# Second cross-attention of a two-layer decoder: keys and queries projected two batches ahead, maxima spread over the steps of a batch

**Profiler page.** One profiled execution on the slowest core, in us unless ns is written; L12 is line 12 of the kernel. 1 busy time (PEld: TensorE's weight loads), 2 busy tenths in 40 slices (PEclk: granted clock), 3 DMA queues, 4 the chain that ended last, 5 costly groups with the idle time before them and its releaser, 6 DMA issues. The chain is left out here.

```text
span 2831.9 us, 43328 instructions
## 1 busy us (share of the span) xinstructions
PE 2576.1 (91%) x13388; PEld 1790.0 (63%) x13388; DVE 1871.6 (66%) x3264; ACT 1325.4 (47%) x2183; POOL 1052.9 (37%) x643
## 2 busy tenths in 40 slices
PE   7769999999999999999999958858999999998797
PEld 6747777776767777777677746643445544543675
DVE  4576667776767667766767669977677667664312
ACT  0034545544444545544454435423665665665443
POOL 1015554455554555455555636603212211210211
PEclk6579999999999999999999969967999999999798
DMA  2020000000000000000000000005323323320000
GB/s 91 0 77 11 22 22 23 1 21 23 22 18 5 22 23 22 2 22 22 23 10 2 1 0 1 0 5 150 85 53 73 84 56 70 84 53 21 1 0 12
DMA packets 24528, 87.19 MB, mean 31 GB/s; under 512 B 8203, under 2 KB 10696, under 8 KB 23640
## 3 DMA queue, kind: packets, MB, share of 16 engines
q1 hardware_dynamic: 23920, 84.98, 11.6%
q10 hardware_dynamic: 432, 0.07, 0.0%
HBM read 48.61 MB, written 0.82 MB: 17 GB/s over the span
## 5 line engine op out<-in xcount | busy, mean ns | idle before, releaser
L795 POOL TENSOR_TENSOR acc<-acc,p 120x800 f32<-120x800 f32 (+1 forms) x320 | 607.9, 1900 | 585.0 <-ACT p L733 580.2
L647 PE MATMUL pvb<-p,ctxN 120*128 120x400 f32 (+1 forms) x1536 | 586.0, 503 | 11.1 <-issue 10.6
L862 DVE TENSOR_TENSOR p<-ring,krs 120x800 f32<-120x800 f32 (+1 forms) x384 | 379.1, 987 | 228.5 <-PE ring L637 218.2
L712 ACT ACTIVATE sq<-knb 121x512 f32<-121x512 f32 (+1 forms) x372 | 222.3, 597 | 588.9 <-PE knb L570 324.4
L1737 ACT ACTIVATE c_p<-c_ring 120x400 f32<-120x400 f32 (+1 forms) x768 | 344.6, 501 | 270.5 <-PE c_ring L1659 270.5
L733 ACT ACTIVATE p<-p,bias 120x800 f32<-120x800 f32 (+1 forms) x384 | 367.8, 958 | 150.1 <-DVE p L862 149.6
L647 PEld LDWEIGHTS pvb<-p,ctxN 120*128 120x128 f32 (+1 forms) x1536 | 289.4, 190 | 159.1 <-issue 14.9
L1849 DVE TENSOR_REDUCE c_mx<-c_aux 128x1 f32<-128x480 f32 (+3 forms) x624 | 358.2, 644 | 3.9 <-PE c_aux L1641 0.9
L635 PE MATMUL ring<-qp_high,ctx_high 128*120 128x400 f32 (+1 forms) x768 | 348.8, 454 | 5.3 <-DVE p L862 3.5
L1659 PE MATMUL c_ring<-c_qstack,c_kstack 97*120 97x400 f32 (+1 forms) x768 | 251.0, 408 | 23.7 <-ACT c_p L1737 16.1
L637 PE MATMUL ring<-qp_high,ctx_low 128*120 128x400 f32 (+1 forms) x768 | 265.9, 346 | 0.0
(11 more groups left out here) (249 smaller groups left out, 4059.9 us busy)
## 6 DMA issues: line engine op xcount, KB each, us to landing
c_kstack<-c_khigh SPq DMA_DIRECT2D x128, 180.5 KB, 3.8
ctx_in<-in_ctxT SPq DMA_DIRECT2D x16, 722.0 KB, 4.3
c_ctxT<-in_ctxT SPq DMA_DIRECT2D x16, 722.0 KB, 4.1
c_kstack<-c_klow SPq DMA_DIRECT2D x64, 180.5 KB, 3.8
ctxN<-in_ctxN SPq DMA_DIRECT2D x16, 720.0 KB
w_up<-in_w_up SPq DMA_DIRECT2D x2, 2048.0 KB
w_down<-in_w_down SPq DMA_DIRECT2D x1, 2048.0 KB
w_down<-in_w_down SPq DMA_DIRECT2D x1, 1024.0 KB
```

The costliest lines, as they stand in the source:

```text
L647: t = pe.matmul(pvb[:, a, 0:4 * L], ctxN[u][0:rows(c), c, :], p[s % 4][0:rows(c), a * 4 * L:(a + 1) * 4 * L], start=(c == 0), stop=(c == C ...
L795: pool.tensor_tensor(acc[half][0:r, :], acc[half][0:r, :], p[s % 4][0:r, :], ALU.add).then_inc(s_acc, 1)
L862: dve.tensor_tensor(p[s % 4][0:r, :].rearrange("p (a h l) -> p a h l", a=2, h=4), ring[0:r, 2 * (i % 2):2 * (i % 2) + 2, 0:4 * L].rearrang ...
```

**Old kernel.**

| what | value |
|---|---|
| time, median of three runs | 2833.78 us |
| the profiled execution: its time, its span | 2833.85 us, 2831.9 us |
| TensorE matmuls busy, of the span | 2576.1 us (91%) |
| VectorE busy | 1871.6 us (66%) |
| ScalarE busy | 1325.4 us (47%) |
| GpSimd busy | 1052.9 us (37%) |
| reductions of the maxima, line 1849, 624 | 358.2 us, mean 644 ns |
| exponentials, line 1737, 768 | 344.6 us, mean 501 ns |
| scores, line 1659, 768 matmuls | 251.0 us, mean 408 ns |

**Reference program.**

```python
q = jnp.einsum('btf,hfd->bhtd', x_to, Wq) + bq[None, :, None, :]
k = jnp.einsum('bsf,hfd->bhsd', x_from, Wk) + bk[None, :, None, :]
v = jnp.einsum('bsf,hfd->bhsd', x_from, Wv) + bv[None, :, None, :]
scores = jnp.einsum('bhtd,bhsd->bhts', q, k) / jnp.sqrt(jnp.float32(DH))
attn = jax.nn.softmax(scores, axis=-1)
out = jnp.einsum('bhts,bhsd->bhtd', attn, v)
concat = jnp.transpose(out, (0, 2, 1, 3)).reshape(out.shape[0], out.shape[2], H * DH)
return concat @ Wo.T + bo
```

**Patch.** Keys and queries of batch b+2, instead of b+1, are projected during batch b, in steps 10 to 14. `k16` and `q16` are doubled, so that the maxima of batch b+1 can begin in step 0 of batch b. They are spread over steps 0 to 21. Values stay one batch ahead, in steps 3, 7 and 8; the tail is in steps 4 to 6; `TURN` moves from step 21 to step 22. Ahead of the loop, the keys and queries of batches 0 and 1 are projected. `narrow` (the bf16 copy of the keys) is done in thirds, and GpSimd's work is cut in two: `spread_queries` for b+2, `stack_queries` for b+1. The bank of a unit follows from its number in the whole order, and its count of semaphore steps is one everywhere.

```diff
-        k16 = n.sb("c1_k16", [D, S], BF16)
+        k16 = [n.sb(f"c1_k16_{u}", [D, S], BF16) for u in range(2)]
...
-        q16 = n.sb("c1_q16", [D, HEADS * L], BF16)
+        q16 = [n.sb(f"c1_q16_{u}", [D, HEADS * L], BF16) for u in range(2)]
...
-        plan = {0: [0], 1: [1], 2: [2, 3], 3: [4, 5], 4: [6, TURN_SUMS], 5: [LAST_V, TURN_CAT], 6: [OUT], 21: [TURN]}
-        FIRST, AFTER = 6, 20
-        for i in range(3 * TILES):
-            plan.setdefault(FIRST + i * (AFTER - FIRST) // (3 * TILES), []).append(MAXIMA + i)
-        first_plan = [i for i in range(UNITS) if i not in TAIL]
+        plan = {3: [VALUES[0]], 4: [TURN_SUMS], 5: [TURN_CAT], 6: [OUT], 7: [VALUES[1]], 8: [VALUES[2]],
+                10: [KEYS[0]], 11: [KEYS[1]], 12: [KEYS[2]], 13: [QALL], 14: [QT], 22: [TURN]}
+        spread = [2, 2, 2, 1, 2, 2, 2, 1, 1, 2, 1, 1, 1, 1, 2, 2, 2, 2, 3, 3, 3, 1]
+        at = 0
+        for s_, m_ in enumerate(spread):
+            plan[s_] = plan.get(s_, []) + MAXIMA[at:at + m_]
+            at += m_
+        steady = [w for s_ in range(NS) for w in plan.get(s_, [])]
+        first = [(-2, w) for w in FAR] + [(-1, w) for w in MAXIMA[:12]] + [(-1, w) for w in FAR + VALUES] + \
+                [(-1, w) for w in MAXIMA[12:] + [TURN]]
...
-            batch(0, 0, 1, tail=False)
-            with eng.Fori(0, (B - 2) // 2) as i:
+            batch(0, 0, 2, tail=False)
+            with eng.Fori(0, (B - 4) // 2) as i:
                 batch(2 * i + 1, 1, i + 2)
-                batch(2 * i + 2, 0, i + 2)
-            batch(B - 1, 1, 0, prep=False)
+                batch(2 * i + 2, 0, i + 3)
+            batch(B - 3, 1, B // 2)
+            batch(B - 2, 0, 0, far=False)
+            batch(B - 1, 1, 0, prep=False, far=False)
...
-                    if prep and s < 3:
-                        keep_high(b, s)
-                    if prep and s == 2:
+                    for i in range(3):
+                        if far and KEYS[i] in plan.get(s, []):
+                            keep_high(b, i)
+                        if far and KEYS[i] in plan.get(s - 1, []):
+                            narrow(b, u, i)
+                    if far and QT in plan.get(s, []):
                         keep_high_queries(b)
-                        narrow(b)
```

More of the change, by code:

```diff
@@ L1515, in cross_attention_1 @@
         s_half = n.sem("c1_s_half")
[L1519 to L1522, removed]
+        KEYS = [("k", i) for i in range(3)]
+        QALL, QT, TURN = ("qa", 0), ("qt", 0), ("turn", 0)
+        VALUES = [("v", i) for i in range(3)]
+        TURN_SUMS, TURN_CAT, OUT = ("ts", 0), ("tc", 0), ("out", 0)
         TAIL = [TURN_SUMS, TURN_CAT, OUT]
[L1525 to L1535, removed]
-        plan = {0: [0], 1: [1], 2: [2, 3], 3: [4, 5], 4: [6, TURN_SUMS], 5: [LAST_V, TURN_CAT], 6: [OUT], 21: [TURN]}
-        FIRST, AFTER = 6, 20
-        for i in range(3 * TILES):
-            plan.setdefault(FIRST + i * (AFTER - FIRST) // (3 * TILES), []).append(MAXIMA + i)
-        first_plan = [i for i in range(UNITS) if i not in TAIL]
+        FAR = KEYS + [QALL, QT]
@@ new lines, in cross_attention_1 @@
+        MAXIMA = [("m", i) for i in range(3 * TILES)]
+        LAST_MAX = MAXIMA[-1]
+        plan = {3: [VALUES[0]], 4: [TURN_SUMS], 5: [TURN_CAT], 6: [OUT], 7: [VALUES[1]], 8: [VALUES[2]],
[5 more added lines that the diff above has]
+            at += m_
@@ new lines, in cross_attention_1, with held @@
+        steady = [w for s_ in range(NS) for w in plan.get(s_, [])]
+        first = [(-2, w) for w in FAR] + [(-1, w) for w in MAXIMA[:12]] + [(-1, w) for w in FAR + VALUES] + \
+                [(-1, w) for w in MAXIMA[12:] + [TURN]]
+        place = {w: i for i, w in enumerate(steady)}
+        early = {(b_, w): i for i, (b_, w) in enumerate(first)}
+        UNITS = len(steady)
+        def held(b):
+            return [w for w in steady if not (w in TAIL and b == 0 or w in FAR and b + 2 >= B
+                                              or w not in TAIL and b + 1 >= B)]
@@ L1544, in cross_attention_1, with number, bank_of @@
+        START = len(first) + len(held(0)) - UNITS
+        def number(b, w):
+            if not isinstance(b, int):
+                return UNITS * b + (START + place[w])
+            if b < 0:
+                return early[b, w]
+            return len(first) + sum(len(held(j)) for j in range(b)) + held(b).index(w)
+        def bank_of(b, w):
+            return (number(b, w) if isinstance(b, int) else START + place[w]) % SLOTS
         block = n.ctx.enter_context(nc.Block())
         def batches(eng, batch):
-            batch(0, 0, 1, tail=False)
@@ L1559, in _, with planned @@
+            batch(B - 2, 0, 0, far=False)
+            batch(B - 1, 1, 0, prep=False, far=False)
+        def planned(s, prep, far, tail):
+            for w in plan.get(s, []):
+                if tail if w in TAIL else far if w in FAR else prep:
+                    yield w
         @block.sync
@@ L1563, in load, with stack_keys @@
                   .then_inc(s_ctx[u], 16)
-            def stack_keys(b, u):
-                sp.wait_ge(s_ufree, unit(b - 1, QALL))
+            def stack_keys(j, u):
+                sp.wait_ge(s_ufree, number(j - 2, KEYS[2]) + 1)
+                if not (isinstance(j, int) and j < 2):
+                    sp.wait_ge(s_score, NS * (j - 1))
                 for g in range(4):
@@ L1571, in stack_keys, with send_row, load_after_values, batch @@
                                      src[32 * g:32 * g + 32, :].bitcast(F32)).then_inc(s_stack, 16)
-            def send_row(b, u):
-                sp.wait_ge(s_ufree, unit(b - 1, TURN) + 1)
+            def send_row(j, u):
+                sp.wait_ge(s_ufree, number(j - 1, TURN) + 1)
                 sp.dma_start(qstack[u][STACK:STACK + 1, :].bitcast(F32).rearrange("a (t p) -> a t p", t=TILES),
                              neg[:, :].bitcast(F32)).then_inc(s_row, 16)
+            def load_after_values(j, u):
+                sp.wait_ge(s_unit, number(j - 3, VALUES[2]) + 1)
+                load(j, u)
+            def batch(b, u, nth, prep=True, far=True, tail=True):
+                if prep:
+                    stack_keys(b + 1, 1 - u)
+                if prep and not (isinstance(b, int) and b + 3 >= B):
+                    load_after_values(b + 3, 1 - u)
+                if prep:
+                    send_row(b + 1, 1 - u)
             load(0, 0)
@@ L1581, in _ @@
             stack_keys(0, 0)
+            load_after_values(2, 0)
+            send_row(0, 0)
             for dst, src in ahead:
                 sp.dma_start(dst, src).then_inc(s_ahead, 16)
[L1584 to L1593, removed]
+            batches(sp, batch)
             sp.wait_ge(s_ahead, 16 * len(ahead))
@@ L1597, in _, with do @@
         def _(pe):
[L1598 to L1604, removed]
+            def do(b, u, w):
+                what, i = w
+                before, bank = number(b, w), bank_of(b, w)
+                if not (isinstance(b, int) and before < SLOTS):
                     pe.wait_ge(s_ufree, before + 1 - SLOTS)
-                bank = i % SLOTS
-                if i < 3:
+                if what == "k":
                     lo, hi = THIRDS[i]
                     t = pe.matmul(aux[:, bank, 0:hi - lo], k["wk2"][:, :], ctxT[u][:, lo:hi], start=True, stop=True)
-                elif i == QALL:
-                    tokens = xT[:, bass.ds((b + 1) * L, L)]
+                elif w == QALL:
+                    tokens = xT[:, bass.ds((b + 2) * L, L)]
                     for g in range(4):
@@ L1614, in do @@
                                       start=True, stop=True)
-                elif i == QT:
-                    t = pe.matmul(aux[:, bank, 0:L], k["wq2"][:, :], xT[:, bass.ds((b + 1) * L, L)],
+                elif w == QT:
+                    t = pe.matmul(aux[:, bank, 0:L], k["wq2"][:, :], xT[:, bass.ds((b + 2) * L, L)],
                                   start=True, stop=True)
-                elif i in VALUES:
+                elif what == "v":
                     for a in range(4):
-                        c = 4 * VALUES[i] + a
-                        t = pe.matmul(aux[0:rows(c), bank, a * D:(a + 1) * D], ctxT[u][:, off(c):off(c) + rows(c)],
+                        c = 4 * i + a
+                        t = pe.matmul(aux[0:rows(c), bank, a * D:(a + 1) * D], ctxT[1 - u][:, off(c):off(c) + rows(c)],
                                       k["wv2"][:, :], start=True, stop=True)
-                elif i == TURN_SUMS:
+                elif w == TURN_SUMS:
                     pe.wait_ge(s_take, 2 * b)
@@ L1627, in do @@
                                          pvs[:, j // 2, (j % 2) * L:(j % 2 + 1) * L], k["ident"][:, :])
-                elif i == TURN_CAT:
-                    pe.wait_ge(s_ufree, unit(b, TURN_SUMS) + 1)
+                elif w == TURN_CAT:
+                    pe.wait_ge(s_ufree, number(b, TURN_SUMS) + 1)
```

(152 more changed lines are left out.)

4 lines of the change are left out of this document (removed).

**Effect.** The kernel needs nearly the same time, 0.18% less.

The change makes the kernel barely faster: 2826.06 us (median of 20 runs, 2818.46 to 2833.57) against 2831.92 us (20 runs, 2826.19 to 2836.03), ratio 0.9982 with the interval 0.9974 to 0.9989, 5.9 us. The profiled execution happened to be the fastest of the 20, 2818.46 us.

A forecast was written before the change was run, and what follows sets the result against it. Bounds of a 42 us batch: VectorE in 14 steps with maxima, TensorE in projections, score-exponential-score in bare steps. Spreading gives 39.3 us, the row's wait makes 40.3, 1.7 less, 23 us in 14 batches: 2812 us, range 2790 to 2840.

The forecast's parts named there:

- The spreading gains: Batch loop: maxima spread over 22 steps instead of 14, VectorE no longer gating them; a batch takes 39.3 us before the row's wait.
- A step without side work: Batch loop, steps without maxima or projections: bound by score, exponential, score, 1.13 us each, from 11 exponentials in 6.2 us.
- The rival: Steps with maxima: TensorE has no room, 1.13 us and units add up, nothing gained; 2849 us; slower by over 0.2% given 0.18.
- That turning the maxima a step later exposes the transfer of their row: Batch boundary: the row, turned in step 22 instead of 21, has a step less of cover; about 1 us a batch exposed.
- The step that failed: Batch boundary: 1 us exposed for the row of maxima makes the batch 40.3 us, 1.7 less than before.
- The other step that failed: Ahead of the loop: projecting the second batch costs about what the loop's last batches save; no size of its own.

**Why the prediction was right in direction and wrong in size.**

The forecast was 2812 us, 22 us less than before; the gain measured is 5.9 us (2831.92 to 2826.06, ratio 0.9982). The time lies in the forecast range, but a gain within 0.2% had been given a chance of only 0.15, and one above it 0.67.

The main cause of the small gain: the turning of the maxima one step later exposes the DMA of their row, TensorE then idles 1.3 us at each batch, and in five or six of the 13 middle batches its clock falls after it. With the turning put back in step 21, and the maxima packed into one step less, the kernel took 2811.95 us, 16.2 us less than the changed kernel beside it (2828.16); in the kernel before, the same one-step move alone cost 23.0 us (2832.78 to 2855.78). The idle time itself had been forecast, at 1 us a batch. What the forecast lacked is the fall of the clock, 10.6 us in the trace near the median time, and 9.3 us net ahead of the first batch, in the first batch and in the last.

- **The spreading gains: right.** The forecast put a batch at 39.3 us without the wait and 40.3 with it, against 42 before. Measured at full clock: 40.25 us, of it 1.3 idle for the row. VectorE, which had gated 23.2 us of a batch, is a limit for 12.2 us now. Two maxima in a step make 1.37 us (forecast 1.35).
- **A step without side work: mis-sized, without effect.** It was given as 1.13 us, from 11 exponentials in 6.2 us; the starts of the scores in the kernel before (2115.11, 2116.33, 2117.55) show 1.22, so that only some ten exponentials belong to 6.2 us. Two smaller slips have no effect either: VectorE was busy for 29.5 of 42.0 us, not 29.3 of 42.1, and 14 batches of 1.7 us are 24 us, not 23.
- **The rival, that each maximum simply adds its 0.20 us to the step it is in: refuted.** 1.22 + 2 x 0.20 would be 1.62 us for a step with two maxima; it takes 1.37.
- **That turning the maxima a step later exposes the transfer of their row by about 1 us a batch: right in the mechanism, the size 1.3 instead of 1.** The line of the profile that it rested on was misread: the 2.6 us of waiting there were one wait, ahead of the first batch, and not spread over six batches. What made the row just in time were 2.51 us between copy and score against 2.39 us of transfer, a slack of 0.12.
- **The step that failed: "1 us a batch is exposed. That gives 40.3 us."** The wait was priced by its length alone. In the trace near the median time, six of 13 middle batches start at a lowered clock and take 1.5 us more (one 3.0), 10.6 us together. With five useless matmuls in each wait, so that TensorE stays at work, the clock stayed at 1.00 behind the first batch, all middle batches took 40.0 to 40.3 us, and the kernel took 2817.28 us, 10.9 us less than the changed kernel beside it.
- **The other step that failed: that the second batch's projection ahead of the loop "costs about what the loop's last batches save".** From the first copy of the keys to the first row the time grew from 31.2 to 40.05 us, 8.9 us; the first batch grew by 5.0, since ScalarE waits 4.2 us for stacked keys that land behind the experts' weights, and the last batch saves only 4.6. Of the 8.9 us, 4.1 are TensorE's idle time for GpSimd's queries, with the values no longer there to fill it; with the values projected first, the stretch took 37.1 us. Loading the weights earlier brought the first batch from 47.0 to 41.25 us. Neither of these two showed in the kernel's time beyond its interval.

The sum, for the trace of the changed kernel near the median (span 2826.0 us) against that of before (2831.9): middle batches at full clock -23.0, lowered clock +10.6, ahead of the first batch +8.9, first batch +5.0, last batch -4.6, together -3.1 us. Another -2.5 us lies in the stages before, which the change does not touch, and -0.3 behind the last row: -5.9 in all. How much of the -2.5 belongs to the change is open; the same stages ended 6 us apart in the two traces of the changed kernel.

**What to carry to other kernels.**

When side work is spread over a loop's steps, look first at what must be sent from one iteration to the next: the transfer here takes 2.39 us and had 0.12 us of slack, so its start must not slip by one step of 1.2 us. A short wait of TensorE at each iteration costs its length and, where the clock falls after it, more than its length again: check the granted clock of the stretch behind the wait. Work that is moved ahead of a loop is not free because the loop's end saves it: here it cost 8.9 us ahead of the loop, where no scores run beside it, and the last batch gave back 4.6.

**What the runs showed of the hardware.**

- A wait of TensorE of only 1.3 us for a DMA, behind a stretch in which it had been busy nearly all the time, is followed by the lower clock in some batches and not in others: 0.54 over 3.6 us behind one wait, 1.00 behind the same wait one batch earlier. In the changed kernel's traces short and long batches alternate over some ten batches; in the kernel before with the turning moved, the long ones come in groups of three, two and two. With the turning back in step 21, the one wait of a matmul for the row behind the first batch was 0.77 us, and the clock fell behind it too (0.79 over the first 8 us of that batch). What decides between the batches is left open.
- The page "TensorE: Matmul & The Clock Gate" of the Trainium skill, section "Part 1: The HAM clock gate", says that the gate that follows TensorE's activity has only its full and its half level and nothing between. The 0.79 and 0.67 over 8 us of a batch's start are then mixtures of both. The traces agree: the stretch of 3.6 us reads 0.54, and inside it the stretches from 2240 to 2241 and from 2241 to 2242 us read 0.50 each.
- That the falls also widen the spread of times is not shown: the changed kernel lay between 2825.0 and 2837.2 us in ten runs, but the kernel before, whose clock never falls behind the first batch, between 2826.2 and 2836.0 in twenty, and the one with the turning moved, whose clock falls in 7 of 15 batches, between 2855.0 and 2859.8 in four.
